# A graph layer and an expert layer on one core: experts in six parts spread over the steps by a table, tokens scattered from an SBUF ring, four answer buffers, the step loop written out

**Profiler page.** How to read it: one execution, slowest core, us unless ns; L and a number is a source line. 1 busy time by engine, 2 the same in 40 slices (tenths; PEclk the granted TensorE clock), 3 DMA queues, 4 the chain that set the end, 5 groups by cost and what they waited for, 6 DMA issues and landing times.

```text
span 3798.2 us, 44392 instructions
## 1 busy us (share of the span) xinstructions
PE 2454.5 (65%) x12646; PEld 2092.7 (55%) x12646; DVE 1643.9 (43%) x4134; ACT 584.4 (15%) x1733; POOL 2378.5 (63%) x2396
## 2 busy tenths in 40 slices
PE   4888872444444444406777777775739898898781
PEld 3766762333333333305666666665628777777661
DVE  8888895333333333312334444444313434422323
ACT  1434420000000000000111111111101221211110
POOL 1333335777777777777777777777677776242336
PEclk8888886777767677757888888887869999999996
DMA  3444403444444344454455554555455565566775
GB/s 117 140 136 136 150 23 74 120 119 119 120 118 119 117 117 118 126 166 134 142 166 161 167 166 142 167 166 154 144 176 175 183 187 175 163 198 207 218 222 179
DMA packets 388052, 562.72 MB, mean 148 GB/s; under 512 B 71308, under 2 KB 301411, under 8 KB 387987
## 3 DMA queue, kind: packets, MB, share of 16 engines
q0 software_dynamic: 112288, 299.43, 27.0%
q1 hardware_dynamic: 229765, 217.72, 18.4%
q10 hardware_dynamic: 45934, 44.79, 3.5%
HBM read 414.77 MB, written 146.78 MB: 148 GB/s over the span
## 4 chain that ended last, share of the span: by engine, by line
POOL 42%; issue 19%; PE 19%; DMA 11%; DVE 6%; ACT 1%; SPq 1%; POOLq 0%; ACTq 0%; DVEq 0%
POOL U L662 36%; PE ps L1488 5%; PE ps L1536 4%; DMA edge_lists<-listed,list_at 4%; PE ps L1524 4%; POOL expert_in L677 3%; PE ps L1392 3%; PE ps L1425 2%; POOL U L709 2%; DMA slot_ft<-slot 2%; DMA U<-expert_out,slot_ft 2%; DMA U<-features,idx 1%; DMA out<-U 1%; PE ps L1402 1%; DVE U L985 1%
## 5 line engine op out<-in xcount | busy, mean ns | idle before, releaser
L662 POOL DMA_INDIRECT U<-features,idx x1862 | 1815.7, 975 | 604.1 <-issue 560.4
L1488 PE MATMUL ps<-U 128*128 128x256 f32 x3724 | 1006.7, 438 | 908.1 <-DMA U<-features,idx 897.1
L1488 PEld LDWEIGHTS ps<-U 128*128 128x128 f32 x3724 | 827.8, 225 | 1067.2 <-issue 868.7
L985 DVE TENSOR_SCALAR U<-iota_row,row_w 128x128 f32<-128x128 f32 x1862 | 488.9, 363 | 231.9 <-PE ps L1488 222.1
L1536 PE MATMUL ps<-U 128*128 128x256 f32 x1952 | 466.5, 394 | 32.0 <-ACT U L1311 32.0
L1524 PE MATMUL ps<-U 128*128 128x256 f32 x1952 | 442.6, 380 | 13.9 <-DVE U L1034 13.9
L618 POOL DMA_INDIRECT edge_lists<-listed,list_at x128 | 182.9, 1429 | 417.6 <-issue 342.2
L1536 PEld LDWEIGHTS ps<-U 128*128 128x128 f32 x1952 | 380.8, 198 | 96.0 <-issue 24.0
L1040 DVE TENSOR_TENSOR U<-ps,U 128x512 f32<-128x512 f32 x122 | 84.3, 691 | 774.0 <-PE ps L1536 773.9
L1524 PEld LDWEIGHTS ps<-U 128*128 128x128 f32 x1952 | 369.7, 190 | 69.0 <-issue 12.5
L1311 ACT ACTIVATE U<-ps,U 128x256 f32<-128x256 f32 x488 | 204.8, 471 | 987.0 <-PE ps L1524 987.0
(11 more groups left out here) (165 smaller groups left out, 1875.9 us busy)
## 6 DMA issues: line engine op xcount, KB each, us to landing
U<-in_W SPq DMA_DIRECT2D x96, 512.0 KB, 4.3
expert_in<-zeros SPq DMA_DIRECT2D x61, 512.0 KB
U<-expert_in SPq DMA_DIRECT2D x122, 256.0 KB, 3.8
expert_out<-U ACTq DMA_DIRECT2D x122, 256.0 KB, 3.0
U<-features,idx POOLq DMA_INDIRECT x1862
residual<-U SPq DMA_DIRECT2D x49, 256.0 KB, 2.4
tokens<-U SPq DMA_DIRECT2D x49, 256.0 KB
U<-tokens SPq DMA_DIRECT2D x49, 256.0 KB, 2.8
```

The costliest lines, as they stand in the source:

```text
L662: q.indirect_dma_start(out=gathered[:, s * CPT + c, :], out_offset=None, in_=features[:, :], in_offset=bass.IndirectOffsetOnAxis(ap=idx[s] ...
L985: last = v.tensor_scalar(onehot_w[:, s * CPT + c, :], iota_row[:, :], row_w[s][:, c, 0:1], row_w[s][:, c, 1:2], ALU.is_equal, ALU.mult)
L1488: last = mm(ps[:, AGG + s, 0:D], onehot_w[:, s * CPT + c, :], gathered[:, s * CPT + c, :], start=(c == 0), stop=(c == CPT - 1))
```

**Timings so far.**

- time, median of 3 runs: 3798.98 us (3797.02 to 3799.76)
- profiled execution: time / span: 3799.94 us / 3798.2 us
- busy: PE, PEld, DVE, ACT, POOL: 65%, 55%, 43%, 15%, 63%
- mean granted TensorE clock: 0.816
- chain that ended last: POOL 42%, issue 19%, PE 19%, DMA 11%, DVE 6%
- weight loads of experts (`U<-in_W`): 96 of 512 KB

**Task.**

```python
edge_index = jnp.stack([src, dst])
x = x + gnn(layernorm(x), edge_index, edge_weight, W, b)   # segment_sum(vals * (H @ W)[col], row) + b
x = x + ffn(layernorm(x)[None], gamma, beta, Wr, br, W1, b1, W2, b2)[0]
# ffn:
xn = layernorm(x) * gamma + beta
top_vals, top_idx = top_k(xn @ Wr + br, 2); w = softmax(top_vals)
for e in range(8):                                         # D 256 -> H 512 -> 256
    y += (gelu(xn @ W1[e] + b1[e]) @ W2[e] + b2[e]) * w_full[..., e, None]
```

**Change tried.** Six parts of 6, 10, 10, 10, 8 and 5 pairs with 19, 27, 27, 27, 23 and 17 groups (140, before 122). A table gives each step its groups: 1 or 2 in steps 8 to 17, 2 or 3 in steps 18 to 37, 3 or 4 in steps 38 to 45, 4 in steps 46 to 48, 112 groups in all; 28 are left for behind the last step. Tokens stay in an SBUF ring of 16 pairs and are scattered from there; the tensor `tokens` in DRAM goes. The gathers and one-hots read their indices and weights straight from the decoded lists (`stage` on ScalarE goes), `xpair` has two halves, and answers have four buffers in place of two, read by `slot` in place. All loops over steps are written out.

```diff
-    PARTS = [(0, 18), (18, 38), (38, PAIRS)]
+    PART_PAIRS = [6, 10, 10, 10, 8, 5]
...
+    LATER, MOST = 2, 4
+    starts = [b + LATER for _, b in PARTS[:-1]] + [PAIRS]
+    STEP_GROUPS, g = [], 0
+    for p in range(PAIRS):
+        part = sum(p >= f for f in starts) - 1
+        m = 0
+        if part >= 0:
+            m = min(MOST, ceil_div(G0[part + 1] - g, starts[part + 1] - p))
+        STEP_GROUPS.append(list(range(g, g + m)))
+        g += m
+    TAIL_GROUPS = list(range(g, GROUPS))
+    RING, YR = 16, 4
...
+        def finals_by(n):
+            early = min(3 * n // 2, TAKES_FIRST)        # TAKES_FIRST = 12
+            late = max(0, (3 * n - 35) // 2)
+            return min(early + late, PARTS[-1][0])
...  # GpSimd
-                hold(pool, s_staged, p * 2 + (s + 1))
-                        in_offset=bass.IndirectOffsetOnAxis(ap=idx[s][:, c:c + 1], axis=0),
+                        in_offset=bass.IndirectOffsetOnAxis(ap=src_row[:, t * CPT + c:t * CPT + c + 1], axis=0),
...
+            for p in range(PAIRS):
+                gather_tile(2 * p)
+                ended = [i for i, (_, b) in enumerate(PARTS) if b == p - 1]
+                for i in ended:
+                    a, b = PARTS[i]
+                    send_pairs(i, range(a, (a + b) // 2))
+                gather_tile(2 * p + 1)
+                for i in ended:
+                    a, b = PARTS[i]
+                    send_pairs(i, range((a + b) // 2, b))
...
+            for j in range(TAKES_FIRST):
+                if j in [a for a, _ in PARTS]:
+                    answered(G0[part_of(j) + 1])
+                take(j)                                 # waits for the answer of pair j - 4
+            send_pairs(last, range(*PARTS[last]))
+            for j in range(TAKES_FIRST, PAIRS):
+                if j in [a for a, _ in PARTS]:
+                    answered(G0[part_of(j) + 1])
+                take(j)
...  # VectorE, behind the last step
+                experts(TAIL_GROUPS[n])
+                for j in range(finals_by(n), finals_by(n + 1)):
+                    final(j)
...
+            for j in range(finals_by(TAILS), PAIRS):
+                final(j)
...  # TensorE
+            for p in range(PAIRS):
+                before_, after_ = halves(STEP_GROUPS[p])
+                sum_tile(2 * p)
+                if p >= 1:
+                    transpose_tokens(p - 1)
+                for g in before_[:1]:
+                    experts(g)
+                if p >= 1:
+                    router(p - 1)
+                for g in before_[1:]:
+                    experts(g)
...
+                sum_tile(2 * p + 1)
+                for g in after_:
+                    experts(g)
```

More of the change, by code:

```diff
@@ L116, in gnn_moe @@
     GT = 256
-    PARTS = [(0, 18), (18, 38), (38, PAIRS)]
+    PART_PAIRS = [6, 10, 10, 10, 8, 5]
+    PARTS = [(sum(PART_PAIRS[:i]), sum(PART_PAIRS[:i + 1])) for i in range(len(PART_PAIRS))]
+    assert PARTS[-1][1] == PAIRS
     def groups_of(a, b):
@@ L123, in gnn_moe @@
     SPLIT = 4
[L125 to L138, removed]
+    NG = [groups_of(*part) for part in PARTS]
+    G0 = [sum(NG[:i]) for i in range(len(PARTS) + 1)]
     GROUPS = sum(NG)
@@ L141, in gnn_moe, with part_of @@
     MAXT = max(2 * (b - a) for a, b in PARTS)
+    LATER, MOST = 2, 4
[10 more added lines that the diff above has]
+    RING, YR = 16, 4
+    assert max(PART_PAIRS) + LATER + 2 <= RING
+    def part_of(p):
+        return next(i for i, (a, b) in enumerate(PARTS) if a <= p < b)
     ctx = ExitStack()
@@ L305, in gnn_moe @@
[L305 to L333, removed]
+        LAST_PAIR = PAIRS - 1
+        T0G, TAILS = TAIL_GROUPS[0], len(TAIL_GROUPS)
+        TOKENS_AT, ROUTER_AT, COUNT_AT, ROUTED_AT = 1, 2, 5, 6
+        TAKES_FIRST = 12
+        def finals_by(n):
+            early = min(3 * n // 2, TAKES_FIRST)
+            late = max(0, (3 * n - 35) // 2)
+            return min(early + late, PARTS[-1][0])
@@ L335, in overflowed, with halves, ring, in_part_sent @@
+        def halves(groups):
+            k = ceil_div(len(groups), 2)
+            return groups[:k], groups[k:]
+        def ring(p):
+            return 2 * (p % RING)
+        def in_part_sent(p):
+            part = part_of(p)
+            return s_sent[part], 64 * PART_PAIRS[part]
         def overflowed(engine):
@@ L375, in _ @@
             load_round0(1, 1, True)
-            assert GROUPS == 122 and ROUNDS0 == 25
+            ZPR = 3
+            zeroing = GROUPS // 2
+            assert GROUPS % 2 == 0 and ROUNDS0 == 25 and zeroing <= (ROUNDS0 // 2 - 1) * 2 * ZPR + 8
             with sp.Fori(1, ROUNDS0 // 2) as i:
@@ L402, in _, with load_up @@
                 sp.dma_start(features[1:N + 1, :], sums[0:N, :]).then_inc(s_sums_copied, 16)
[L404 to L410, removed]
+            def load_up(g):
+                h = g % 2
+                if g in G0:
+                    part = G0.index(g)
+                    sp.wait_ge(s_routed, part + 1)
+                    sp.wait_ge(s_sent[part], 64 * PART_PAIRS[part])
+                new = sp.value_load(group_new[0:1, g:g + 1], min_val=0, max_val=1)
+                if g >= 2:
+                    sp.wait_ge(s_h, (g - 1) * KH)
+                sp.dma_start(xs[:, 2 * h:2 * h + 2, :], in_rows[:, g * 2:g * 2 + 2, :]).then_inc(s_ld1[h], 16)
                 with sp.If(new > 0):
-                    e = sp.value_load(group_ids[0:1, bass.ds(g, 1)], min_val=0, max_val=NE - 1)
+                    e = sp.value_load(group_ids[0:1, g:g + 1], min_val=0, max_val=NE - 1)
                     sp.dma_start(W1g[:, KD * h:KD * h + KD, :], W1_e[:, bass.ds(e * KD, KD), :]).then_inc(s_ld1[h], 16)
@@ L416, in load_up, with load_down @@
                     sp.sem_inc(s_ld1[h], 32)
[L418 to L423, removed]
+            def load_down(g):
+                h = g % 2
+                new = sp.value_load(group_new[0:1, g:g + 1], min_val=0, max_val=1)
+                if g >= 2:
+                    sp.wait_ge(s_y, g - 1)
                 with sp.If(new > 0):
-                    e = sp.value_load(group_ids[0:1, bass.ds(g, 1)], min_val=0, max_val=NE - 1)
+                    e = sp.value_load(group_ids[0:1, g:g + 1], min_val=0, max_val=NE - 1)
                     sp.dma_start(W2g[:, KH * h:KH * h + KH, :], W2_e[:, bass.ds(e * KH, KH), :]).then_inc(s_ld2[h], 16)
@@ L468, in load_dispatch @@
-            def load_dispatch(j, h, first):
-                if not first:
-                    sp.wait_ge(s_sent[h], (j - h) * 32)
-                sp.dma_start(tok_ring[:, 2 * h:2 * h + 2, :], tok_tiles[:, bass.ds(j * 2, 2), :]).then_inc(s_tok_ld[h], 16)
-                sp.dma_start(slot_st[h][:, :, :], slot[:, bass.ds(j * 2, 2), :]).then_inc(s_tok_ld[h], 16)
-            def dispatch(part):
-                a, b = PARTS[part]
-                sp.wait_ge(s_routed, part + 1)
-                sp.wait_ge(s_tok_st[0], b * 16)
-                load_dispatch(a, 0, part == 0)
-                load_dispatch(a + 1, 1, part == 0)
-                if part == 0:
-                    with sp.Fori(a // 2 + 1, b // 2) as i:
-                        load_dispatch(i * 2, 0, False)
-                        load_dispatch(i * 2 + 1, 1, False)
@@ L487, in sp_step_sending @@
-            def sp_step_sending(p, groups):
-                a, b = PARTS[1]
-                pairs = list(range(a + 2, b))
[L491 to L495, removed]
-                store_pair(p - 1, False)
-                sp.wait_ge(s_res_st[0], p * 16)
-                load_x_single(p)
@@ L500, in sp_any_step @@
-            def sp_any_step(p, groups):
-                if isinstance(p, int) and p == FFN_STEPS[1][0] - 1:
-                    sp_step_sending(p, groups)
-                else:
-                    sp_step_all(p, groups)
-            def tokens_sent(p):
-                for part in range(2):
-                    if p == FFN_STEPS[part][0]:
-                        for s in range(2):
-                            sp.wait_ge(s_sent[s], 64 * PARTS[part][1] // 2)
-            run_steps(sp, sp_any_step, dispatch, begin=tokens_sent)
@@ L514, in load_final @@
-            def load_final(j, h, first):
-                if not first:
-                    hold(sp, s_out, j - 1)
-                    sp.wait_ge(s_out_st[h], (j - h) * 8)
-                sp.dma_start(out_ring[:, 2 * h:2 * h + 2, :], res_tiles[:, bass.ds(j * 2, 2), :]).then_inc(s_fetch_ld[h], 16)
-                sp.dma_start(slot_ft[h][:, :, :], slot[:, bass.ds(j * 2, 2), :]).then_inc(s_fetch_ld[h], 16)
-            def store_final(j, h):
-                sp.wait_ge(s_out, j + 1)
-                sp.dma_start(out_tiles[:, bass.ds(j * 2, 2), :], out_ring[:, 2 * h:2 * h + 2, :]).then_inc(s_out_st[h], 16)
@@ new lines, in _ @@
+            load_x(0)
+            load_x(1)
+            for p in range(PAIRS):
+                groups = STEP_GROUPS[p]
+                for g in groups[:2]:
+                    load_up(g)
+                    load_down(g)
```

(238 more changed lines are left out.)

404 lines of the change are left out of this document (122 added, 282 removed).

**Effect.** The kernel now needs 4.3% less time.

The changed kernel takes 3636.85 us (median of 4 runs, 3632.21 to 3638.59) against 3798.0 us for the kernel before (median of 4 runs here): 0.9568 of the time, 95% interval 0.9554 to 0.9583. That is 161 us less, where the forecast of 3510 us meant 288.

The account below looks back on a forecast made before the run. GpSimd's gathers and scatters were taken to bound the kernel from 610.5 to 3222.1 us before the change; after it, gathers ending near 3218 us plus a 300 us tail gave 3518, stated as 3510 us, between 3445 and 3600.

Parts of the forecast that it names:

- The end of the gathers: Middle stage on GpSimd: gathers forecast to end near 610 + 2328 + 220 + 60 = 3218 us.
- The forecast cost of the four-group steps: Beside the gathers: about six steps of four groups cost 4 us each, 51.9 us against 47.5.
- the forecast 2328: GpSimd's middle stage: 1862 gathers at 0.95 us and 0.30 us of issue, 1.25 us each, make 2328 us.
- 94 us of other stalls: Kernel before, GpSimd's gather stage: some 94 of the 2612 us put down to stalls beyond gathers and scatters.
- the 60 us forecast in their place: Changed kernel's gather stage: stalls of 60 us in place of 94, without index copies and token reads.
- The tail: Behind the last gather: 28 groups, first group and last scatter, last answers and store, 300 us in all.
- last gather to the first of the 28 groups: Front of the tail: 10 us for the first group and for the scatter of the last part.
- start of the last group to the end: End of the tail: nine takes of 5 us and the last latency and store, 55 us.
- 28 groups at 8.1 to 8.6 us: Tail behind the last gather: 28 groups at the pace where nothing disturbs them, 235 us.
- the 3518 us that the forecast's terms add up to: Whole kernel: gathers ending near 3218 us plus a tail of 300 us; the forecast was then given as 3510.
- The rival to slower: TensorE, in order, waits for weights and delays sums and gathers: 300 us later, about 3820 us; slower given 0.04.

**Why the prediction was right in direction and 127 us too low.**

**Main cause of the gain: groups moved beside the gathers.** GpSimd's 1862 gathers set the length of the middle stage, and TensorE had room there. The changed kernel works 112 expert groups in it and leaves 28 behind the last gather; before it was 72 and 50. With the table held to two groups in a step and all else of the change kept, 31 groups went back behind the gathers and the kernel took 3899.65 us: 263 us more than the changed kernel (8.5 us for each group) and some 100 us more than the kernel before (3803.2 us beside that run). The rest of the change, without the spreading, is therefore no gain as a whole; its parts were not tried one by one. Six parts need 18 more groups than three, and those only come free beside the gathers. The prediction put the gain in this place, and that held.

**The end of the gathers: right.** Forecast was 3218 us for the last gather; it started at 3201.6 us, before at 3222.1. GpSimd's idle time at the gathers from causes other than issue fell from 43.7 to 6.5 us and a gather from 975 to 966 ns (17.6 us over all), against 24 more scatters at about 1.3 us. The steps with three and four groups cost no time that shows: apart from 6.5 us ahead of the first gather GpSimd waited for issue alone, and gathers and scatters with their issue add up to the whole stage (1798.1 + 567.0 us for gathers, 225.8 us for 176 scatters, 2590.9 us in all, from 611.6 to 3202.5). The forecast cost of the four-group steps, 51.9 us against 47.5, so 4 us each, was not there. The starts of the last sums on TensorE, two for each step of four groups, show a step in 48.4 to 48.8 us (3134.25 to 3182.61 and 3109.97 to 3158.77), level with 38 gathers at 1.27 us:

```profile
3109.97 8.40 PE L1348 MATMUL ps<-U 128*128 128x256 f32 x38
...
3134.25 8.50 PE L1348 MATMUL ps<-U 128*128 128x256 f32 x38 [0.40 <-DMA U<-features,U]
...
3158.77 8.40 PE L1348 MATMUL ps<-U 128*128 128x256 f32 x38
...
3182.61 8.50 PE L1348 MATMUL ps<-U 128*128 128x256 f32 x38
```

Two errors of the sum nearly cancelled, so the closeness is luck in part. It took 1.25 us for a gather, from the median of 949 ns; with the mean of 975 and the issue it was 1.28 before and 1.27 after. That makes 2365 us for all of them, 37 more than the forecast 2328. The "94 us of other stalls" of before were for the larger part this difference (43.7 us were waits for other causes), and the 60 us forecast in their place came out as none between the gathers.

**The tail: the step that failed.** It was forecast at 300 us and measured 434 us. Its terms, for the changed kernel and for the same kernel with eight residual buffers in place of four, the start of each group read from VectorE's copy of its input:

| term | forecast | changed kernel | eight residual buffers |
|---|---|---|---|
| last gather to the first of the 28 groups | 10 | 31 | 31 |
| 28 groups | 235 (8.1 to 8.6 each) | 336 for 27, 12.4 each | 271 for 27, 10.0 each |
| start of the last group to the end | 55 + one group | 67 | 67 |

The failed term is "28 groups at 8.1 to 8.6 us". It took the rate of groups that nothing disturbs and added nothing for the answers taken among them; it priced a pair's answers by GpSimd alone, 5 us, which for three pairs in two groups is 7.5 us a group and fits under 8.1. It did not follow SyncE. There, in one in-order list, stand the loads of the groups and, for each pair of tiles, the store of the answer and the fetch of the residual for four pairs later. With four buffers that fetch goes into the buffer just stored, so SyncE waits for the store to land before it issues anything else: 45 waits, 179.8 us in the tail. The inputs and weights of the next group are issued behind them. In the last 14 groups one started every 13.2 us.

That this wait is the cause is shown by taking it away with another buffer: with eight residual buffers, each fetch issued as early as in the changed kernel but into a buffer stored four pairs ago, the waits are gone and the kernel takes 3572.5 us, 64 us less. The bytes are the same and move faster (306 in place of 235 GB/s in the last groups), so the bytes did not set the changed kernel's pace. Moving the fetch two pairs later was no cure: SyncE's waits went, VectorE then waited 150 us for residuals that came too late, and the time fell by only 20 us, to 3617.1 us.

**What is left of the 127 us.** 64 went with the waits for stores. With those gone, leaving out the weight loads of the last 17 groups saves 27 us more (3545.7 us, one run; with the waits in place the same omission saved 63). So the waits cost most by holding back the weights: without these loads they are worth 28 us (3573.7 to 3545.7). And with the waits gone the loads still cost, with the DMA engines 93% busy. The remaining 28 us above the 3518 us that the forecast's terms add up to come mainly from the front of the tail: 21 in the stretch up to the first of the 28 groups, which holds the landing of the last gather (6.7 us), the last sum (8.5 us) and the two late groups of the last step, forecast together as 10 us; and some 27 in the first seven groups, which share VectorE with the last pair's norms, its routing and twelve early answers, and start 12.7 us apart even with eight buffers (3230.85 to 3307.29 us for six of them). The end adds 4 us, and the gathers, which ended 16 us before the forecast, give part of it back. These terms were read from the traces and not isolated by a run.

**The rival to slower, groups that hold back the sums and so the gathers, did not happen**, though weight loads went from 96 to 188: beside the gathers of the changed kernel GpSimd waited for no sum.

**What to carry to other kernels.**

When work is moved into the shadow of a bound engine, price what is left outside by every in-order list that it shares, the one that only issues DMAs included: here TensorE's work gave 8.1 us for a group, and with the issuing list the last ones took 13. A buffer ring of n gives no slack if the refill goes out straight behind the store that empties it; fetch as far ahead, into a buffer emptied some turns ago. An experiment that moves a wait must be read for where the wait went before its time is used.

**What the runs showed of the hardware.**

A list of DMA issues costs time of its own: for a group with new weights, SyncE took 5.5 to 5.7 us for five loads with their register loads and branches (3446.3 to 3451.9 us in the changed kernel), though each issue is listed at 0.35 to 0.4 us. Ninety-two more loads of 512 KB and 40 more groups beside the gathers did not slow the gathers: 966 ns in the mean, 975 before. The granted clock was lower where TensorE was idle more: 0.83 in the last groups with the waits in place (TensorE busy 66%), 0.92 with eight buffers (84%), 1.00 with eight buffers and without the last weights (94%). With it went the time of a product: 0.236, 0.233 and 0.211 us in the mean.
